# First layer: RoPE angles and sines made inside the feed-forward, bias-row parts regrouped, last output projection issued ahead of the norm transposes

## The diff under test

Four things move, all in layer 0; the arithmetic of every operation stays.

- `tables.angles` (VectorE), `tables.distances` and `tables.sines` (ScalarE) leave the start of the attention. They are issued in the feed-forward: the angles after the copy of `w_down`, their second half (`reduced`) after the statistics of group 0, the distances after the activations of group 1, the sines after those of group 3. The loads they need are issued later.
- VectorE folds eight bias-row parts ahead of the first maxima instead of four, and none in steps 0 to 3; parts 8 to 11 come at step 16, parts 12 to 17 at step 18, ahead of the last projection's addition. The row's loads are issued earlier, its store and reload after the down loads.
- GpSimd folds no matrix parts in steps 14 to 16; the six parts left over follow its last multiplication, in step 17.
- TensorE issues the last output projection ahead of the transposes of the first three normed groups, and VectorE no longer waits for the bias row ahead of scaling those groups.

```diff
--- before.py
+++ after.py
@@ -402,11 +402,12 @@
     with ExitStack() as ctx:
         mats = Butterflies(k, ctx)
         norm = TokenNorm(k, ctx, "l0n")
+        tables.work_space(ctx)
         with ExitStack() as c2:
             w = L0Weights(k, c2)
 
             l0_attention(k, w, mats, tables, norm)
-        l0_ffn(k, mats, norm)
+        l0_ffn(k, mats, tables, norm)
 
 
 def l0_attention(k, w, mats, tables, norm):
@@ -439,9 +440,9 @@
     for job in jobs:
         same = [j for j in jobs[:number[job]] if bank_name(j) == bank_name(job)]
         before[job] = same[-1] if same else None
-    row_parts = {-1: range(0, 4), U: range(2 * mats.ROW_STAGES, mats.PARTS)}
-    for m in range(4):
-        row_parts[m] = range(4 + 2 * m, 6 + 2 * m)
+    FIRST = 8
+    row_parts = {-1: range(0, FIRST), U: range(FIRST, 2 * mats.ROW_STAGES),
+                 STEPS: range(2 * mats.ROW_STAGES, mats.PARTS)}
     of_act = lambda job: job[0][0] in "KQ"
     done_by = {}
     for job in jobs:
@@ -470,7 +471,6 @@
         x_loaded = [sem(f"x_loaded{i}") for i in range(3)]
         made, zeroed = sem("ident_made"), sem("xT_zeroed")
         x_turned, x_taken = sem("x_turned"), sem("x_taken")
-        tables.work_space(ctx)
         block = ctx.enter_context(nc.Block())
         o_bank, t_bank = k.ps_out[0], k.ps_turned
         banks = {"turned0": t_bank[0], "turned1": t_bank[1], "out": o_bank, "jobs": k.ps_out[1]}
@@ -509,17 +509,17 @@
             load_x(0)
             load_x(1)
             w.load(sp)
-            tables.load(sp)
+            mats.load_row(sp, k.dram)
             w.load_values(sp)
             load_x(2)
             load_x(3)
-            mats.load_row(sp, k.dram)
             w.load_out(sp)
             mats.load_up(sp, k.dram)
             tables.load_weights(sp)
             mats.load_bias(sp, k.dram)
+            tables.load(sp)
+            mats.load_down(sp, k.dram)
             mats.join_row(sp)
-            mats.load_down(sp, k.dram)
 
         @block.gpsimd
         def _(pool):
@@ -556,7 +556,7 @@
                                     ).then_inc(d_ready, 1)
                     g.tensor_tensor(dilated(flat(u)), dilated(flat(u)), over(ginv, u % 2, "dilated"), ALU.mult
                                     ).then_inc(d_ready, 1)
-                upto = 8 + max(0, m) * (len(parts) - 8) // U
+                upto = 8 + m * (len(parts) - 8) // U if m < U - 2 else len(parts) if m > U else 0
                 for pass_, n in parts[done:upto]:
                     mats.ready(pool, pass_, n)
                     mats.part(g, own, pass_, n)
@@ -659,9 +659,6 @@
                                 mm = pe.matmul(o_bank[rows, c0:c0 + SEG], vs[:, tg % 2, 2 * t + half, rows],
                                                probsT[:, i, c0:c0 + SEG], start=True, stop=True)
                     mm.then_inc(o_full, 1)
-                    if u == U - 1:
-                        for g in range(NG - 1):
-                            norm.tensor(pe, g)
                 for kind, tg in later[m]:
                     job(kind, tg)
                 u = m - LAG
@@ -677,6 +674,8 @@
                             mm = pe.transpose(t_bank[n % 2][:, t * P:(t + 1) * P], probs[:, u % RING, i, t, :],
                                               k.ident[:, :])
                         mm.then_inc(t_full, 1)
+            for g in range(NG - 1):
+                norm.tensor(pe, g)
 
         @block.vector
         def _(dve):
@@ -702,7 +701,6 @@
                     v_.tensor_tensor(vs[:, tg % 2, s0:s0 + 4, :], bank_of(kind, tg).rearrange("p (s c) -> p s c", c=C),
                                      w.bv[:, :].unsqueeze(1).broadcast_to([P, 4, C]), ALU.add).then_inc(dve_took, 1)
 
-            tables.angles(dve)
             bias_row(-1)
             dve.wait_ge(w.v_loaded, 32)
             for m in range(STEPS + 1):
@@ -734,17 +732,17 @@
                     inv = ginv[:, s, :, :].rearrange("p (i t) g -> p i t g", i=4)
                     v_.tensor_tensor(inv, inv, w.group_weights[:, t0:t0 + GROUP, :].unsqueeze(1).broadcast_to(
                         [P, 4, GROUP, L0_SOFTMAXES]), ALU.mult).then_inc(inv_ready, 1)
+                bias_row(m)
                 for kind, tg in jobs_at[m]:
                     if not of_act((kind, tg)):
                         take(kind, tg)
                         if kind == "Y":
                             dve.wait_ge(dve_took, done_by[kind, tg])
                             norm.vector_stats(own, tg)
-                bias_row(m)
                 if m == U:
-                    row.wait()
                     for g in range(NG - 1):
                         norm.vector_scale(dve, own, g)
+            row.wait()
             dve.wait_ge(norm.xn_ready, NG - 1)
             dve.wait_ge(norm.var_ready, NG)
 
@@ -775,8 +773,6 @@
                 take(kind, tg)
             take_x(2)
             take_x(3)
-            tables.distances(act)
-            tables.sines(act)
             for m in range(STEPS + 1):
                 for kind, tg in early[m]:
                     if of_act((kind, tg)):
@@ -834,7 +830,7 @@
 
 
 
-def l0_ffn(k, mats, first):
+def l0_ffn(k, mats, tables, first):
 
     nc = k.nc
     CH = L0_HID // P
@@ -928,8 +924,10 @@
                                          ).then_inc(h_ready, 1)
                 if g == 1:
                     first.scalar_store(act, NG - 1)
+                    tables.distances(act)
                 if g >= 2:
                     norm.scalar_root(act, g - 2)
+            tables.sines(act)
             norm.scalar_store(act, 0)
             norm.scalar_root(act, 2)
             norm.scalar_store(act, 1)
@@ -948,12 +946,15 @@
             first.vector_scale(dve, own, NG - 1)
             dve.wait_ge(down_turned, 1)
             v_.tensor_copy(w_down[:, :, :], k.ps_turned[0][:, :].rearrange("p (c e) -> p c e", e=C)).then_inc(down_ready, 1)
+            tables.angles(dve)
             for g in range(NG):
                 dve.wait_ge(y_full, g + 1)
                 dve.wait_ge(based, g + 1)
                 v_.tensor_tensor(group(g), group(g), k.ps_out[g % 2][:, :], ALU.add).then_inc(y_added, 1)
                 dve.wait_ge(y_added, g + 1)
                 norm.vector_stats(own, g)
+                if g == 0:
+                    tables.reduced(dve)
                 if g >= 1:
                     norm.vector_scale(dve, own, g - 1)
             norm.vector_scale(dve, own, NG - 1)
@@ -1011,11 +1012,11 @@
 
     def angles(self, dve):
 
-        c, v_ = Count(dve, self.own), self.k.nc.vector
+        c = self.count = Count(dve, self.own)
+        v_ = self.k.nc.vector
         ang, turns, freq = self.rope[:, 0, :], self.turns, self.freq
-        dve.wait_ge(self.made, 1)
+        dve.wait_ge(self.made, 2)
         c.done(v_.tensor_copy(turns, self.posi[:, :]))
-        dve.wait_ge(self.made, 2)
         c.step(v_.tensor_copy(self.first, self.ints[:, :]))
         c.done(v_.tensor_scalar(self.dist[:, 0:L], turns, self.first, None, ALU.add))
         c.done(v_.tensor_scalar(self.dist[:, L:TABLE], turns[:, 0:TABLE - L], self.first, float(L), ALU.add, ALU.add))
@@ -1023,6 +1024,11 @@
         c.done(v_.tensor_scalar(self.ap[:, :], self.ap[:, :], 0.01, None, ALU.max))
         c.step(v_.tensor_scalar(ang, turns, freq[:, 0:1], None, ALU.mult))
         c.step(v_.tensor_scalar(turns, ang, 1 / TWO_PI, ROUND, ALU.mult, ALU.add))
+
+    def reduced(self, dve):
+
+        c, v_ = self.count, self.k.nc.vector
+        ang, turns = self.rope[:, 0, :], self.turns
         c.step(v_.tensor_scalar(turns, turns, ROUND, None, ALU.subtract))
         for part in (PI_A, PI_B, PI_C):
             c.step(v_.scalar_tensor_tensor(ang, turns, -part, ang, ALU.mult, ALU.add))
```

## The program it belongs to

```python
x = L0_attn_x
x = _layernorm(x + _L0_attn_ref(x, Wq, bq, Wk, bk, Wv, bv, Wo, bo))      # segments of 64, 16 heads, dilated neighbours
x = _layernorm(x + _L0_ffn_ref(x, W_exp, b_exp, up_weights, up_bias, ...))
x = _layernorm(x + _L1_attn_ref(x, qkv_w, out_w, bias_p, bias_a, rope_freqs))
...
# _L0_ffn_ref: 9 butterfly stages on the 512 hidden features, before and after the gelu
h = x @ W_exp + b_exp
h = butterfly(h, up_weights, 512); h = gelu(h + up_bias)
h = butterfly(h, down_weights, 512); y = h @ W_con + b_con + down_bias
# _L1_attn_ref: tables of cos, sin (from the angles) and of distances
ang = pos[:, None] * rope_freqs[None, :]; c, s = cos(ang), sin(ang)
dist = abs(pos[None, :] - pos[:, None]);  kb = -p * log1p(a * dist)
```

## The kernel as it stood

| what | us |
|---|---|
| time, median of 3 runs | 2726.45 (2725.44 to 2728.88) |
| profiled execution: its own time | 2725.4 |
| profiled execution: span | 2723.6 |
| PE busy | 2487.5 (91%) |
| DVE busy | 1810.0 (66%) |
| ACT busy | 1537.7 (56%) |
| POOL busy | 1258.7 (46%) |

### One profiled run, no edit

The page is one execution under the profiler, slowest core; times in us unless marked ns, Lnnn a source line. Parts: engine busy times, 40 slices in busy tenths (PEclk is TensorE's granted clock), DMA queues, the critical chain, the costliest instruction groups (busy, mean ns, idle before and its releaser), DMA issues. The chain is left out here.

```text
span 2723.6 us, 52858 instructions
## 1 busy us (share of the span) xinstructions
PE 2487.5 (91%) x20724; PEld 1492.6 (55%) x20724; DVE 1810.0 (66%) x3337; ACT 1537.7 (56%) x2923; POOL 1258.7 (46%) x1640
## 2 busy tenths in 40 slices
PE   6867999999999999898898779998969999989998
PEld 4754577777777777576476423333532222227776
DVE  8984676776677667686587566664558888853333
ACT  5544566666666665576475545564125776764443
POOL 6761666666666666453243246663343333320000
PEclk8987999999999999999999889998988999999999
DMA  3101100010010000211011031000023000000000
GB/s 121 67 2 62 27 21 24 23 25 24 20 25 24 24 21 13 73 33 29 20 34 29 23 113 36 32 32 4 1 60 125 27 24 25 24 1 1 5 5 9
DMA packets 55914, 87.29 MB, mean 32 GB/s; under 512 B 18186, under 2 KB 26378, under 8 KB 54515
## 3 DMA queue, kind: packets, MB, share of 16 engines
q1 hardware_dynamic: 55668, 83.91, 10.6%
HBM read 46.32 MB, written 7.34 MB: 20 GB/s over the span
## 5 line engine op out<-in xcount | busy, mean ns | idle before, releaser
L1295 POOL TENSOR_TENSOR l_probs<-l_probs,l_row_inv 128x1024 f32<-128x1024 f32 x256 | 481.5, 1901 | 290.2 <-DVE l_row_inv L1406 290.2
L2594 ACT ACTIVATE l_probs_T<-bank 128x512 f32<-128x512 f32 (+3 forms) x896 | 439.4, 555 | 267.3 <-PE bank L2449 264.4
L2519 DVE TENSOR_REDUCE l_lowest<-bank 128x1 f32<-128x1024 f32 (+7 forms) x512 | 486.9, 984 | 154.8 <-PE bank L2431 83.0
L1418 DVE CUSTOM_DVE_ANT_0 l_probs<-bank,l_neg_bias 128x1024 f32<-128x1024 f32 x256 | 303.3, 1222 | 201.5 <-PE bank L1325 199.9
L1489 ACT COPY l_probsT<-bank 128x512 f32<-128x512 f32 x256 | 149.9, 586 | 297.9 <-PE bank L1342 297.9
L1479 ACT ACTIVATE l_probs<-l_probs,l_neg_max 128x1024 f32<-128x1024 f32 x256 | 292.6, 1146 | 13.1 <-DVE l_neg_max L1418 9.6
L2428 PE MATMUL bank<-l_k_rows,l_q_rows 72*128 72x512 bf16 (+2 forms) x896 | 270.8, 375 | 28.0 <-DMA l_q_rows<-l_parts_q 22.1
L2449 PE MATMUL bank<-l_q_rows,l_k_rows 120*128 120x512 bf16 (+3 forms) x896 | 261.4, 361 | 21.3 <-POOL l_q_rows L2354 18.4
L1342 PEld LDWEIGHTS bank<-ident,l_probs 128*128 128x128 f32 x2048 | 220.3, 141 | 102.3 <-POOL l_probs L1295 88.6
L1325 PE MATMUL bank<-l_k,l_q 64*128 64x512 f32 x1024 | 259.6, 626 | 11.4 <-DVEq L48 7.1
L2466 PE MATMUL bank<-l_probs_T,l_v_pair 128*32 128x512 f32 (+3 forms) x1792 | 251.3, 561 | 11.3 <-issue 4.3
(11 more groups left out here) (365 smaller groups left out, 4083.2 us busy)
## 6 DMA issues: line engine op xcount, KB each, us to landing
l_rot_across<-l_rot SPq DMA_DIRECT2D x256, 64.0 KB, 2.0
l_k_rows<-l_parts_k SPq DMA_DIRECT2D x64, 144.0 KB
l_q_rows<-l_parts_q SPq DMA_DIRECT2D x192, 48.0 KB
f1l_v_skewed<-f1l_v SPq DMA_DIRECT2D x64, 130.0 KB, 2.3
f_coef<-in_L_up_weights SPq DMA_DIRECT2D x3, 1536.0 KB, 12.5
f_coef<-in_L_down_weights SPq DMA_DIRECT2D x9, 512.0 KB, 5.7
f_w<-in_L_w SPq DMA_DIRECT2D x2, 2304.0 KB, 15.5
f1w_tab<-in_F_xpos SPq DMA_DIRECT2D x2, 1024.0 KB, 6.7
```

What stands on the lines that cost most here:

```text
L1295: nc.gpsimd.tensor_tensor(p, p, rinv[:, u:u + 1].broadcast_to([P, L]), ALU.mult).then_inc(p_full.sem, 1)
L1418: nc.vector.tensor_tensor_reduce(probs[:, n % RING, j, :], slots[j][:, :], nbias[:, odd, j, c0:c0 + L], 1.0, HUGE, ALU.add, ALU.min, nmax[ ...
L2519: v_.tensor_reduce(low[:, j, 0, qt:qt + 1], s_slot[place["scores", p, n] % 2][:, 0:seen(qt)], AX.X, ALU.min).then_inc(s_free, 1)
L2594: nc.scalar.activation(pT[:, slot_of(t - 1, n), c0:c1], ring[bank][:, c0 - half * 512:512], ACT.Exp, scale=-1.0).then_inc(e_full, 1)
```

## Measured

The kernel needs nearly the same time, 0.39% less.

The changed kernel took 2716.61 us (median of 6 runs, 2714.29 to 2718.49) against 2727.66 us before (6 runs beside it); the ratio is 0.9961 with a 95% interval of 0.9950 to 0.9971, so 7.9 to 13.6 us less. A second set of runs of the same code gave 0.9966 (0.9954 to 0.9978). The prediction was 2717.5 us.

A forecast was written before the change was run, and what follows sets the result against it. The prediction took VectorE to set the pace where the change acts, with GpSimd and TensorE limiting the early steps. Start 8.4 plus end 1.1 minus feed-forward 0.5 gave 9.0 us saved: 2717.5 us, range 2712.5 to 2722.5.

The forecast's parts named there:

- The first maxima: Start of layer 0's attention: with angles gone and eight parts done by about 11, maxima start at 14.9, 8.4 us won.
- The row parts that leave the steps count for nothing: Steps 1 to 3: bias-row parts leaving them took another 9 us of VectorE, but nothing was counted for them.
- The mechanism I named: Early steps: GpSimd becomes late, first multiplication only 2 to 5 us earlier; in step 4 TensorE's chain cannot be shortened by VectorE.
- So the lead settles near 8.4 us: After the early steps: the lead won at the first maxima stays near 8.4 us, with nothing added for removed row parts.
- The end: End of the attention: VectorE's addition after the last projection put at 201 instead of 202.13, 1.1 us sooner.
- GpSimd's last multiplication would start 4.4 us sooner: End of the attention: GpSimd without matrix parts starts its last multiplication near 177 instead of 181.42 us.
- The feed-forward: Feed-forward of layer 0: angles and distances fit into idle time; sines and a second table load cost 0.5 us.
- the forecast of 9.0 us: Whole kernel: 8.4 from the start plus 1.1 from the end minus 0.5 in the feed-forward; faster by over 0.2%, chance 0.84.

## Afterwards

### Why the prediction was right

The change made the kernel 11.05 us faster by the medians (2716.61 against 2727.66 us, ratio 0.9961, 0.9950 to 0.9971). The main cause is the start of the attention: VectorE no longer computes the next layer's angles and slowed parts of the feed-forward's bias row (row parts) ahead of the first maxima (14.57 instead of 23.34 us), and has no row parts in steps 0 to 3. With the start's changes alone (and the end of before) the kernel took 2718.69 us against 2726.47 us, ratio 0.9970 (0.9957 to 0.9983); with the end's changes alone 2725.88 us, ratio 0.9996 (0.9987 to 1.0006), which cannot be told from zero.

**The first maxima (VectorE's first work on the scores), put at 14.9 instead of 23.34 us: right.** They came at 14.57. Before, the scores lay ready from 14.8 us while VectorE worked off the angles (to 15.9) and four row parts for 7.4 us. In the changed kernel eight parts take 2.5 us, because GpSimd still waits for its weights: a sum of 8x64 elements takes 0.21 us alone and 1.2 to 1.8 us while GpSimd adds and multiplies without a pause. Timeline of VectorE before:

```profile
18.36 1.19 DVE L356 TENSOR_TENSOR f_row_parts<-f_row_parts_tmp 8x64 f32<-8x64 f32 x1
...
39.46 1.83 DVE L356 TENSOR_TENSOR f_row_parts<-f_row_parts_tmp 8x64 f32<-8x64 f32 x1
```

In the profile with the end's changes alone, whose start is that of before, GpSimd happened to pause for 1.03 us: two row parts then took 0.6 us instead of 3.8, and the first maxima came at 19.76 us. Maxima of 128x1024 from PSUM took 1.2 us beside a busy GpSimd as well, and so did row sums of 128x1024 from SBUF (1.21 us at 35.14 us in the changed kernel). The Trainium skill, page "SBUF — State Buffer", section "Who interferes with whom", has the same division: a VectorE instruction with two inputs in SBUF contends with GpSimd's reads, `tensor_reduce` on trn2 never does. The trace agrees with that rule, by the numbers above. The 14.57 us are one profile: in three others, of kernels with the tables moved, the scores themselves came later, and the first maxima at 16.39 to 16.67 us, so the lead there was 6.7 to 7.0 us.

**"The row parts that leave the steps count for nothing": wrong.** I held that 9 us less of VectorE work in steps 1 to 3 would vanish behind GpSimd and TensorE; the two parts that leave step 0, another 2.0 us, I did not count. With the tables moved but the row parts left in the steps, the kernel took 2722.88 us, ratio 0.9985 (0.9976 to 0.9994): 4.1 us less than before. With the start's changes complete it took 8.2 us less, in the two sets of the changed kernel 9.3 and 10.6. So removing the row parts is worth some 4 to 6 us more, about as much as moving the tables. The profiles agree: among those with first maxima at 16.39 to 16.67 us, the last maxima came at 161.59 us with the row parts in the steps, and at 154.28 and 157.63 without. The mechanism I named is there in part: in the changed kernel VectorE waits 1.95 us for TensorE in step 0, 3.56 us at step 3, where GpSimd is late, and 1.32 us for TensorE at step 5. But that is 6.8 of the 10.9 us, and the lead rose from 8.77 us at the first maxima to 11.32 at step 5.

**"So the lead settles near 8.4 us": 8.73 in the profile, partly by chance.** Windows from 90 to 100 us of the changed kernel and then of the one with the start alone (columns: window, its us, busy time of PE, PEld, DVE, ACT and POOL, granted clock, DMA share, GB/s):

```profile
90.00:100.00 10.00, 8.98 (x124) 7.66 (x125) 6.50 (x7) 6.19 (x10) 9.03 (x7) 0.52 0.01 2
```

```profile
90.00:100.00 10.00, 8.61 (x218) 7.49 (x212) 7.99 (x9) 8.17 (x12) 9.04 (x7) 0.91 0.01 2
```

At a granted clock of 0.52 step 8 took 12.10 us from maxima to maxima (10.89 before), at 0.91 it took 9.86; in the changed kernel with 64 transposes behind the steps it took 11.00 at 0.66. In the five profiles without row parts in the steps (one of them with 12 parts ahead of the first maxima instead of 8) the last maxima came 12.6, 10.7, 10.6, 8.7 and 7.3 us sooner than before, 10.0 in the mean, so the 8.4 was about 1.6 us too low, for want of what the steps gave. That it met the 8.73 of the one profile is luck: what the steps gave there was lost again at the low clock. All are measured against one profile of the kernel before, whose own milestones move from execution to execution too.

**The end, put at 1.1 us: 1.98 us at the last projection's addition, then all of it lost.** That GpSimd's last multiplication would start 4.4 us sooner within the end was right (12.11 us behind the last maxima instead of 16.52). From the last maxima to that addition it took 35.25 instead of 37.23 us. That the feed-forward would give it back was a step I had not made: with the projection and the transposes done, TensorE has nothing for the 8.01 us in which VectorE finishes the row, and starts the feed-forward at a granted clock of 0.50, the lower of its two levels (1.2 GHz). The stretch from the last maxima to the first addition is 54.50 us, against 54.32 before. With 64 transposes added on TensorE in that idle stretch it was 50.71 us, the clock stayed at 1.00, the first eight projections took 3.70 instead of 6.68 us, and the kernel took 2714.95 us beside 2719.33 for the changed one (ratios to the kernel before 0.9932 to 0.9965 and 0.9954 to 0.9978, which overlap). The Trainium skill, page "TensorE: Matmul & The Clock Gate", section "What's actually happening", describes two levels of the clock, the lower one for an idle array. The trace agrees: 0.50 from 192 to 194 us, while TensorE stood idle.

The four row parts that the change puts at step 16, beside GpSimd, took 6.5 us there. With the end's changes alone these four stand in steps 2 and 3, and the feed-forward's first product came 36.81 us after the last maxima instead of 38.08.

**The feed-forward, put at a loss of 0.5 us for the sines and a second table load: nothing.** Timeline of ScalarE and VectorE in the changed kernel, in order of time:

```profile
223.28 1.28 ACT L1046 ACT_TABLE_LOAD   x1
...
226.85 1.15 ACT L1050 ACTIVATE l_rope<-l_rope,l_freq 128x1024 f32<-128x1024 f32 x1
...
228.49 1.28 ACT L221 ACT_TABLE_LOAD   x1
229.78 0.20 ACT L221 ACTIVATE f0n_rstd<-f0n_rstd 128x4 f32<-128x4 f32 x1
...
230.68 0.17 DVE L216 TENSOR_SCALAR f0n_rstd<-f0n_mean_var 128x4 f32<-128x4 f32 x1
230.76 0.17 DVE L227 RECIPROCAL f0n_rstd<-f0n_rstd 128x4 f32<-128x4 f32 x1
```

The root for group 2 is done at 229.98 us; VectorE needs it at 230.76, behind the last group's statistics. From the first addition to the second layer's first product it took 24.90 us, 24.96 before.

So the forecast of 9.0 us was near because two misses cancelled in part: the steps gave more than nothing, the end gave nothing instead of 1.1. In the profile the lead was 8.77 us at the first maxima, 8.73 at the last, 10.71 at the last projection's addition, 8.55 at the first addition of the feed-forward and 8.61 at the second layer's start. That the whole span fell by 11.1 us and the first layer by 8.6 stays without a cause in the change: the unchanged rest of the kernel moved between 2476.9 and 2484.5 us over the eight profiles.

What stays open: the split of the gain between the tables and the row parts is known only to some 2 to 3 us, since the intervals of the runs are that wide, and the row parts were not moved without the tables. Not run either was the changed kernel with all twelve parts ahead of the first maxima and the new end.

### What to carry to other kernels

Small two-input operations of VectorE belong where GpSimd is idle: here eight of them cost 2.5 us ahead of GpSimd's work and up to 2.3 us each beside it. When one engine's work is taken off a pipelined stretch, follow the lead from step to step instead of writing it off; here some 4 to 6 of 10.9 us survived. And a reordering that lets TensorE finish early only to idle can be paid back in clock at the next stage, so measure to the first result behind the next barrier, not to the barrier.

### What the hardware showed that was not expected

- The same code gave first maxima at 14.57 and 16.67 us in two executions: the first scores began 1.2 us later and took 2.01 instead of 1.21 us. In the kernel before, the same 64 products took 2.02 us at a granted clock of 0.50 (28 to 30 us); but at the first scores the clock's column reads 1.00 in both profiles, so that the clock is the cause there too is not shown. A profile's milestone in the first layer is known to some 2 us, its position at the last maxima to some 3.5 us (154.16 to 157.63 us in four profiles with the same code up to there).
- TensorE's eight projections took 3.70 us after 1.03 us of idle time, with the granted clock at 1.00 throughout; 5.40 us after 2.86; 6.62 us after 4.85; and 6.68, 6.24 and 5.61 us after 8.01 or 8.02 us. After 2.86 and 4.85 us the clock was still 1.00 in the idle stretch and fell only once TensorE was at work again (0.58 from 206 to 208 us in the kernel before; 0.70 from 192 to 194 us with 28 transposes). So the length of the idle time alone does not give the price.
- Four scalings of 128x128 on VectorE took 1.12 us alone and 5.21 us while GpSimd folded matrix parts without a pause.
